# Overlapping layer 2 with layer 3 and layer 3 with layer 4 in a four-layer graph network

## The chip, the core and the metric

The kernel runs on one core of a Trainium2 chip. TensorE (PE) multiplies matrices out of SBUF into PSUM, ScalarE (ACT), VectorE (DVE) and GpSimd (POOL) work on whole tiles, and SyncE (SP) issues the DMAs. Each engine runs its own instructions strictly in order, and engines wait for each other only through semaphores. The metric is the device time of one execution in microseconds (us); smaller is better.

## The reference

Four layers run one after the other on 32 graphs of 256 nodes with 384 features each. The code counts the layers from 0, the text from 1: layer 3 is `n == 2`, layer 4 is `n == 3`.

```python
x = _layernorm(x + _L0_gnn_ref(x, adj, Wq, bq, Wk, bk, Wv, bv, beta))   # 12 heads, masked by adj
x = _layernorm(x + _L1_gnn_ref(x, adj, Wq, Wk, Wv, bv, Wo, bo))         # 12 heads, scores + adj, then @ Wo.T
x = _layernorm(x + _L2_gnn_ref(x, adj, Wl, bl, Ws, bs, Wr, br, ln_w, ln_b))
x = _layernorm(x + _L3_gnn_ref(x, adj, adj, Wq, Wk, Wv, bv, Wo, bo))    # as layer 2, scores + 2 adj

# layer 3 runs this twice, with weights of its own each time
u = einsum('bid,bjd->bij', h, h) / temper
delta = softmax(u) * adjacency_matrix
attn = delta / (sum(delta) + 1e-10)
hl, hs, hr = h @ wl.T + b_l, h @ ws.T + b_s, h @ wr.T + b_r
ctx = (attn * upper) @ hl + diag(attn)[..., None] * hs + (attn * lower) @ hr
h = relu((ctx - mean) / sqrt(var + LN_EPS) * g + beta)
```

## The kernel before

All work is in fp32 accuracy: each operand of a projection is a pair of fp32r tiles, high (written by ACT, `L_w_hi`) and low (what is left, by DVE, `L_w_lo`), and `parts3` multiplies three terms for each of three chunks of 128 features, nine matmuls in all.

**Layers 1, 2 and 4** are written as halves, `half(i, b, prev, cur, nxt, later)`, one per graph, two in a turn of a loop over 16 pairs. A half has 12 steps, one per head. In it the heads of graph `2i+b` are scored (`scores`, L956), shifted by the adjacency (`L_shifted`, L1423, DVE), exponentiated (ACT, L1214), transposed (`probsT`, L983) and multiplied by the values (L1016), POOL folds the shifted scores for a check on zero rows (L818, L823), the graph after it is projected to keys, queries and values in eight uses of two PSUM banks (`proj`), and the graph after that is turned (`TURNED`, transposes at L894, parts `L_xT`). The projected keys and queries (`L_kq_parts`) are spread by twelve DMAs of SP into `L_kq_stack` (L681) before they can be scored. The output of a graph follows one and two halves later: `L_rz_wide`, `L_onT`, then two output projections in layers 2 and 4, the sum with the residual in `y`, its statistics, POOL's `rstd` and DVE's apply (L1361).

**Layer 3** is written as units, `unit(i, u, this, nxt, ...)`, one per graph and sub-layer. A unit transposes its input (L1074), takes 18 matmuls of scores, finishes the unit before it on PE (`att<-L_hp,L_dT`, L1097), multiplies six products (`PRODUCTS`) in two banks, and between the fourth and the fifth transposes the edges (`L_delta`, L1108) and the input of the next unit. DVE turns edges into `L_dT`, and normalises the unit before (`normalise`, L1530 to L1550). ACT moves each product to `L_hp`, POOL adds its bias (L848). Units of sub-layer 2 need the normalised `L_h` of sub-layer 1; the order of units keeps one of another graph between the two, but for the first and the last pair.

**Between layers.** Layer 2 is joined to layer 1: its first halves are interleaved step by step with layer 1's last ones. The other two changes of layer are not: the last half of layer 2 is drained, ACT waits for the last `y` and splits all six matrices of layer 3 (`prepare`, L1157, with DVE's L1311), SP loads ten bias rows and the last two matrices, and then unit 0 starts. In the same way, after the last unit of layer 3, ACT and DVE split four matrices of layer 4 (24 high parts, 24 low ones) and graph 0 is turned and projected with nothing beside it. `select` sets the semaphore counts of a layer, so that code of two layers can be written in any order.

Tiles of layer 3 lie in the same memory as tiles of the others: in the kernel before they overlap `L_edge`, `L_kq_parts`, `L_kq_stack` and `L_shifted`.

Of the kernel before, what the change touches and what calls it, by code (L numbers as in the profile page):

```python
# [139 lines left out]
class Layer:  # L140


    def __init__(self, n):
        self.n = n
        self.attn = n != 2
        self.joined = n == 1
# [74 lines left out]
    def alloc_units(self, sb):  # L221
# [3 lines left out]
        self.norms = [*self.norms, Norm(sb, n + "sub_")]  # L225
        self.h = sb(n + "h", [P, T, D])
        self.hp = sb(n + "hp", [P, 3, T, D])
        self.rows = sb(n + "rows", [P, SUBS, 5, D])
        self.e, self.delta = sb(n + "e", [P, QT, N]), sb(n + "delta", [P, QT, N])
        self.dT = sb(n + "dT", [P, 6, P])  # L230
        self.rowmax, self.negmax = sb(n + "rowmax", [P, QT]), sb(n + "negmax", [P, QT])
        self.total, self.dsum = sb(n + "total", [P, QT]), sb(n + "dsum", [P, QT])
        self.diag, self.rdel = sb(n + "diag", [P, T]), sb(n + "rdel", [P, T])
        self.scr = sb(n + "scr", [P, P])
        self.c = sb(n + "c", [P, QT, D])
# [39 lines left out]

SPLITS = {(0, 5): (0, 0), (0, 6): (0, 1), (0, 7): (0, 2), (0, 8): (1, 0), (0, 9): (1, 1), (0, 10): (1, 2),
# [20 lines left out]
def halves(eng, L, half, following, start_leads):  # L297

    if not L.joined:
        drain(half(-1, 0, False, False, False, True))
        drain(half(-1, 1, False, False, True, True))
        drain(half(0, 0, False, True, True, True))
        drain(half(0, 1, True, True, True, True))
# [5 lines left out]
    if not following:  # L311
        for steps in ends:
            drain(steps)
        return
# [23 lines left out]
def units(eng, unit):  # L338

    def pair(i, before, last):
# [7 lines left out]
        for u, (this, nxt) in enumerate(zip(order, following), 1):  # L352
            unit(i, u, this, nxt, before, last, u == hurried, u - 1 == hurried)
            before, last = this, before

    unit(0, 0, (0, 0), (0, 1), None, None, False, False)
    pair(0, (0, 0), None)
    with eng.Fori(1, PAIRS - 1) as i:
        pair(i, (1, -1), (0, 0))
    pair(PAIRS - 1, (1, -1), (0, 0))  # L360
    unit(PAIRS, 1, None, None, None, (1, -1), False, False)
# [34 lines left out]
def build(nc, x_in, adj_in, w, out):  # L396
    ctx = ExitStack()
    with ctx:
# [37 lines left out]
        x_full = sem("x_full")  # L436
        x_hi = sem("x_hi")
# [59 lines left out]
        alloc(layers[2].alloc_units)  # L497

        def enter(L):
# [5 lines left out]
            if L.attn:  # L505
                for s in stacked:
                    s.per = 16 * 3 * len(STACKS[L.proj])
                x_full.per = x_hi.per = x_split.per = TURNS
# [65 lines left out]
        def run(eng, program, start_leads):  # L574
# [3 lines left out]
            for L, (prepare, body) in zip(layers, parts):  # L578
                select(L.n)
                if not L.joined:  # L580
                    prepare()
                if not L.attn:
                    body()
                    continue
                halves(eng, L, body, parts[L.n + 1][1] if L.joins else None, start_leads)
# [6 lines left out]
        def _(sp):  # L592
# [3 lines left out]
            def program(L):  # L596
# [37 lines left out]
                def load_next(b):  # L634

                    sp.wait_ge(stored[b].h, stored[b].at(of_parity(PAIRS, b), 0))
                    sp.dma_start(L.x[:, 0:QT, :], dst_x[b][0]).then_inc(x_loaded[b].h, 16)
                    sp.dma_start(L.adj[:, 0:QT, :], adj_v[b][0]).then_inc(adj_loaded[b].h, 16)

                def prepare():  # L640
                    if L.n == 0:
                        load(0, 0)
                        for k in range(end):
                            load_matrix(k)
# [1042 lines left out]
```

## Time and profile before

| | us |
|---|---|
| median of 3 runs | 3643.57 |
| lowest and highest run | 3642.39, 3646.05 |
| the profiled execution | 3645.6 |
| its span, first to last instruction | 3643.9 |

| engine | busy us | share of the span |
|---|---|---|
| PE | 3510.1 | 96% |
| DVE | 2944.6 | 81% |
| ACT | 2395.8 | 66% |
| POOL | 1928.6 | 53% |

The page counts PE's busy time over all layers. The changes of layer are found in its 40 slices, where PE's digit falls and ACT's share changes: layer 2 ends near 1640 us, layer 3 near 2760 us. At a change, the row that counts is the one with idle time before it: the number in brackets is how long the engine stood, and the name behind the arrow is what ended it. Where the arrow says "issue", no releaser was found.

### The profile page before, as it was taken

What the parts mean: (1) busy time and instruction counts of PE and PEld (TensorE: products, weight loads), DVE (VectorE), ACT (ScalarE), POOL (GpSimd) and SP (SyncE); (2) the same over time, 40 slices, a digit from 0 to 9 for tenths busy, and PEclk for the clock granted to TensorE, in tenths of its full rate; (3) what the DMA queues carried; (4) which work ended last, traced back from release to release, by engine and by line L of the source; (5) the groups of instructions that cost most, each with busy time, mean ns of one, the idle gap of its engine ahead of it and who ended that gap; (6) DMA issues with size and microseconds to landing.
All of it is one profiled execution on the core that took longest, in us unless ns stands there. A gap on an engine that the chain in (4) does not pass through costs nothing. (4 is left out here: it accounts for less than half of the span.)

```text
span 3643.9 us, 100596 instructions
## 1 busy us (share of the span) xinstructions
PE 3510.1 (96%) x26752; PEld 3128.3 (86%) x26752; DVE 2944.6 (81%) x10104; ACT 2395.8 (66%) x7672; POOL 1928.6 (53%) x2700
## 2 busy tenths in 40 slices
PE   7999999999999999986999999999997999999998
PEld 6888888888888888876988889888886889888886
DVE  5888888888787787775888888888886878787877
ACT  5888888888888888872322223232324888888886
POOL 2222222237666676762545445454444667667765
PEclk9999999999999999997999999999998999999999
DMA  5555555555556555542001101101103555556563
GB/s 155 141 150 149 149 149 149 149 144 143 134 121 138 118 138 125 127 101 91 29 31 35 35 24 35 35 25 38 31 24 87 123 136 125 137 122 140 121 141 82
DMA packets 204177, 376.00 MB, mean 103 GB/s; under 512 B 31664, under 2 KB 138416, under 8 KB 203952
## 3 DMA queue, kind: packets, MB, share of 16 engines
q1 hardware_dynamic: 203952, 373.81, 41.4%
q14 instruction: 183, 1.50, 0.1%
q8 instruction: 42, 0.69, 0.1%
HBM read 96.87 MB, written 50.33 MB: 40 GB/s over the span
## 5 line engine op out<-in xcount | busy, mean ns | idle before, releaser
L1214 ACT ACTIVATE L_probs<-L_shifted,L_negmax 128x256 f32<-128x256 f32 x2304 | 1149.0, 505 | 93.2 <-DVE L_negmax L1423 87.0
L1423 DVE CUSTOM_DVE_ANT_0 L_shifted<-scores,L_edge 128x256 f32<-128x256 f32 x2304 | 877.2, 420 | 378.8 <-PE scores L956 265.2
L818 POOL TENSOR_TENSOR L_fold<-L_shifted 128x256 f32<-128x256 f32 x768 | 598.4, 779 | 424.2 <-DVE L_negmax L1423 355.6
L983 PE MATMUL probsT<-ident,L_probs 128*128 128x128 f32 x4608 | 697.9, 273 | 6.5 <-ACT L_pT L1227 4.2
L848 POOL TENSOR_TENSOR L_hp<-L_hp,L_rows 128x384 f32<-128x384 f32 x384 | 409.9, 1075 | 440.9 <-ACT L_hp L1273 436.7
L1227 ACT ACTIVATE L_pT<-probsT 128x512 f32<-128x512 f32 x960 | 563.3, 587 | 28.8 <-PE probsT L983 28.6
L983 PEld LDWEIGHTS probsT<-ident,L_probs 128*128 128x128 f32 x4608 | 533.7, 140 | 15.5 <-issue 7.1
L956 PE MATMUL scores<-L_kq_stack 96*128 96x256 f32 x2304 | 504.4, 300 | 16.9 <-DMA L_kq_stack<-L_kq_parts 9.5
L884 PE MATMUL proj<-L_w_hi,L_xT_odd 128*128 128x384 f32 x1728 | 490.7, 349 | 0.9 <-ACT L_hp L1273 0.7
L884 PE MATMUL proj<-L_w_hi,L_xT 128*128 128x384 f32 x1728 | 488.3, 348 | 2.3 <-DVE L_w_lo L1311 1.9
L1273 ACT ACTIVATE L_hp<-proj 128x384 f32<-128x384 f32 x384 | 188.4, 491 | 456.9 <-PE proj L884 456.4
L1214 ACT ACTIVATION_READ_ACCUMULATOR L_probs<-L_shifted,L_negmax 128x1 f32 x2304 | 452.1, 196 | 0.0
L956 PEld LDWEIGHTS scores<-L_kq_stack 96*128 96x128 f32 x2304 | 362.7, 191 | 64.1 <-DVE L_negmax L1423 50.2
L823 POOL TENSOR_TENSOR L_folded<-L_fold 128x128 f32<-128x128 f32 x768 | 358.1, 466 | 108.8 <-POOL L_fold L818 3.2
L884 PE MATMUL proj<-L_xT,L_w_hi 128*128 128x256 f32 x1728 | 346.8, 297 | 7.2 <-DVE L_kq_parts L1373 4.7
L884 PE MATMUL proj<-L_xT_odd,L_w_hi 128*128 128x256 f32 x1728 | 346.5, 296 | 3.0 <-DVE L_kq_parts L1373 0.7
L884 PEld LDWEIGHTS proj<-L_w_hi,L_xT_odd 128*128 128x128 f32 x1728 | 315.3, 188 | 28.3 <-issue 18.9
L884 PEld LDWEIGHTS proj<-L_w_hi,L_xT 128*128 128x128 f32 x1728 | 315.6, 188 | 25.9 <-issue 18.5
L1016 PE MATMUL att<-L_pT,L_v 128*32 128x256 f32 x4608 | 310.1, 387 | 0.1
L884 PEld LDWEIGHTS proj<-L_xT,L_w_hi 128*128 128x128 f32 x1728 | 269.3, 192 | 31.4 <-issue 19.7
L884 PEld LDWEIGHTS proj<-L_xT_odd,L_w_hi 128*128 128x128 f32 x1728 | 268.7, 191 | 28.4 <-issue 18.9
L884 PE MATMUL proj<-L_w_lo,L_xT 128*128 128x384 f32 x864 | 290.5, 336 | 0.0
(117 smaller groups left out, 7192.8 us busy)
## 6 DMA issues: line engine op xcount, KB each, us to landing
L_kq_stack<-L_kq_parts SPq DMA_DIRECT2D x768, 192.0 KB, 4.0
L_kq_stack<-L_kq_parts SPq DMA_DIRECT2D x768, 96.0 KB, 2.2
x_after<-y SPq DMA_DIRECT2D x96, 384.0 KB, 2.7
x_tiles<-x_after SPq DMA_DIRECT2D x96, 384.0 KB, 3.2
adj_tiles<-adj SPq DMA_DIRECT2D x128, 256.0 KB, 3.4
x_tiles<-x SPq DMA_DIRECT2D x32, 384.0 KB, 3.1
out<-y SPq DMA_DIRECT2D x32, 384.0 KB, 4.2
stage<-L_gnn_Wk SPq DMA_DIRECT2D x3, 576.0 KB, 9.2
```

The lines of the kernel that those rows point to most:

```text
L818: g_.tensor_tensor(L.fold[:], L.shifted[:, h % NSH, :, 0:N // 2], L.shifted[:, h % NSH, :, N // 2:N], ALU.add).then_inc(fold_half.h, 1)
L823: g_.tensor_tensor(L.folded[:, h % FOLDS, :, :], L.fold[:, :, 0:FOLDED], L.fold[:, :, FOLDED:2 * FOLDED], ALU.add).then_inc(fold_done.h, 1)
L848: g_.tensor_tensor(hp, hp, L.rows[:, this[0], m, :], ALU.add).then_inc(hp_ready.h, 1)
L884: mm = t_.matmul(ps, lhsT(a, c), rhs(b, c), start=n == 0, stop=n == len(terms) - 1)
L956: mm = t_.matmul(sc_ps[h % 2][:, N * q:N * q + N], L.kq_stack[:, b, j, 1, c, P * q:P * q + P], L.kq_stack[:, b, j, 0, c, :], start=True, s ...
L983: mm = t_.transpose(pt_ps[h % 2][:, N * kt + P * q:N * kt + P * q + P], L.probs[:, h % NPB, q, P * kt:P * kt + P], ident[:])
L1016: mm = t_.matmul(ps[HD * k:HD * k + HD, 0:N], L.v[:, QT * nb + kt, HD * hh:HD * hh + HD], L.pT[:, (H * nb + hh) % NPT, kt, :], start=kt == ...
L1214: ins = a_.activation(L.probs[:, s % NPB, q, :], L.shifted[:, s % NSH, q, :], ACT.Exp, scale=-1.0, bias=L.row_of(L.negmax, b, s, q), accum ...
L1227: a_.activation(L.pT[:, (H * (n % GP) + h) % NPT, :, :].rearrange("p k n -> p (k n)"), pt_ps[h % 2][:], ACT.Copy).then_inc(pt_act.h, 1)
L1273: a_.activation(L.hp[:, m, QT * (u % 2) + q, :], proj_ps[k % 2][:, 0:D], ACT.Copy).then_inc(proj_act.h, 1)
L1423: ins = v_.tensor_tensor_reduce(L.shifted[:, h % NSH, q, :], sc_ps[h % 2][:, N * q:N * q + N], L.edge[:, QT * (n % GP) + q, :], 1.0, FMAX, ...
```

## The change

**Layer 2 to 3.** The high parts of layer 3's first three matrices are split in ACT's steps 0 to 8 of layer 2's last scored half (graph 31), the low ones one step later on DVE (`split_at`, `SPLIT_AHEAD`). The other three follow at the ends of units 0 and 1 (`UNIT_SPLITS`). Unit 0 becomes a generator with one stop, before its edges: its first part is written ahead of layer 2's last half (the two output projections of graph 31 and their normalisation), its second part behind it. The input of graphs 0 and 1 is loaded in layer 2's last two scored halves. Biases of layer 3 (`rows`) and its `c` now lie in `L_pT` and `L_probs`, and the remaining tiles of layer 3 lie over `L_kq_stack` alone, so that `L_edge` and `L_kq_parts` stay free.

**Layer 3 to 4** (`change`). Layer 4's three first matrices are split at the ends of units of the last pair and before one unit's `L_dT`. Graph 0 of layer 4 is turned before unit 3 of the last pair; steps 0 to 6 (PE) or 0 to 7 (other engines) of its first half, with the six key and query projections, run behind unit 3; unit 4, steps up to 10, the last unit and step 11 follow. Its fourth matrix is split in steps 0 to 2.

New waits: SP for `heads_full` before the bias loads, for `kept`, `edge_ready` and `x_turned` before the early loads, and for `att_free` before the second stack of layer 4; PE for `x_split` before unit 3's scores and for the low parts of a matrix at its first product; ACT for layer 2's last projection before the first split.

```diff
+SPLIT_AHEAD = 3
 def split_at(L, i, b, s):
-    return SPLITS.get((b, s)) if L.joined and isinstance(i, int) and i < 0 else None
+    if L.joined and isinstance(i, int) and i < 0 and (b, s) in SPLITS:
+        return (L.n, *SPLITS[b, s])
+    if L.leads and isinstance(i, int) and (i, b) == (PAIRS - 1, 1) and 0 <= s < SPLIT_AHEAD * KC:
+        return (L.n + 1, *divmod(s, KC))
+    if L.resumes and isinstance(i, int) and (i, b) == (-1, 1) and 0 <= s < KC:
+        return L.n, SLOTS - 1, s
+    return None
+UNIT_SPLITS = {(HIGH, 0, 0): ((0, 3),), (HIGH, 0, 1): ((0, 4), (0, 5)),
+               (LOW_END, 0, 0): ((0, 3),), (LOW_END, 0, 1): ((0, 4), (0, 5)),
+               (HIGH, PAIRS - 1, 1): ((1, 0), (1, 1), (1, 2)),
+               (LOW_MIDDLE, PAIRS - 1, 3): ((1, 0),), (LOW_END, PAIRS - 1, 3): ((1, 1), (1, 2))}
...
-        for steps in ends:
+        for steps in ends[:3]:
             drain(steps)
+        if L.leads:
+            first = following()
+            next(first)
+            drain(ends[3])
+            drain(first)
+        else:
+            drain(ends[3])
...
+def change(last_units, half, steps_before):
+    next(last_units)
+    drain(half(-1, 0, False, False, False, True))
+    next(last_units)
+    start = half(-1, 1, False, False, True, True)
+    for _ in range(steps_before):
+        next(start, None)
+    next(last_units)
+    for _ in range(steps_before, H - 1):
+        next(start, None)
+    drain(last_units)
+    drain(start)
...
-                    if not L.attn:
-
-                        pe.wait_ge(w_lo.h, w_lo.base + KC * len(L.mats))
...
+                    if this and done and isinstance(i, int) and i == PAIRS - 1:
+
+                        pe.wait_ge(x_split.h, x_split.base + TURNS)
...
+                            if isinstance(i, int) and i == 0 and u in (0, SUBS) and q == 0:
+
+                                pe.wait_ge(w_lo.h, w_lo.base + KC * (3 * s + m + 1))
...
+                            elif of != L.n and m == c == 0 and L.leads:
+
+                                act.wait_ge(proj_full.h, proj_full.at(graph(PAIRS - 1, 1), PROJ_USES))
...
+                    if L.leads and isinstance(i, int) and i == PAIRS - 1:
+
+                        wait_apart(sp, kept, kept.at(graph(i, b), 1))
+                        wait_apart(sp, edge_ready, edge_ready.at(graph(i, b), 1))
+                        wait_apart(sp, x_turned, x_turned.at(graph(i, b), TURNS))
+                        load_next_x(b)
+                        load_next_adj(b)
...
+                def first_unit_of():
+                    select(L.n)
+
+                    sp.wait_ge(heads_full.h, heads_full.base)
+                    load_biases()
+                    for k in range(first + STAGES, end):
+                        load_matrix(k)
+                    yield
```

PE at the end of layer 2, before: the turn of graph 31's weights is followed by its output projections, and only then by unit 0 (`probsT<-ident,x_tiles` is the input of graph 0).

```order
L1041 MATMUL att<-ident,L_rz_wide 128x128 x6
L884 MATMUL att<-L_w_hi,L_onT 128x384
L884 MATMUL att<-L_w_lo,L_onT 128x384
...
L1074 MATMUL probsT<-ident,x_tiles 128x128 x6
L884 MATMUL scores<-L_xT 128x256 x18
```

The same place now: unit 0's transposes, scores and four products stand first.

```order
L1162 MATMUL att<-ident,L_rz_wide 128x128 x6
L1197 MATMUL probsT<-ident,x_tiles 128x128 x6
L999 MATMUL scores<-L_xT 128x256 x18
...
L999 MATMUL att<-L_w_hi,L_onT 128x384
L999 MATMUL att<-L_w_lo,L_onT 128x384
...
L1241 MATMUL att<-ident,L_delta 128x128 x4
L1197 MATMUL probsT<-ident,x_tiles 128x128 x6
```

The 18 matmuls of graph 31's output have moved between unit 0's fourth product and its edges.

DVE at the end of layer 3, before, from the last `L_dT` on (`L_c` is the context of the unit that is being finished):

```order
L1633 COPY L_dT<-att 128x128
L1530 SCALAR_TENSOR_TENSOR L_c<-L_c,L_sub_mv,L_rows 128x384 x2
...
L1361 TENSOR_SCALAR y<-y,L_out_mv,L_out_rstd 128x384 x2
L1305 SCALAR_TENSOR_TENSOR L_w_lo<-stage,L_w_hi 128x128 x18
L1311 SCALAR_TENSOR_TENSOR L_w_lo<-stage,L_w_hi 128x384 x6
L1373 TENSOR_TENSOR L_xT<-proj,L_xT 128x512
L1373 TENSOR_TENSOR L_xT<-proj,L_xT 128x256
L1373 TENSOR_TENSOR L_kq_parts<-proj,L_kq_parts 128x256 x6
```

The same place now (`L_probs` holds that context):

```order
L1453 SCALAR_TENSOR_TENSOR L_w_lo<-stage,L_w_hi 128x128 x9
L1789 TENSOR_TENSOR L_dT<-att,behind 128x128
...
L1459 SCALAR_TENSOR_TENSOR L_w_lo<-stage,L_w_hi 128x384 x4
L1523 TENSOR_TENSOR L_kq_parts<-proj,L_kq_parts 128x256
...
L1523 TENSOR_TENSOR L_kq_parts<-proj,L_kq_parts 128x256 x4
L1682 SCALAR_TENSOR_TENSOR L_probs<-L_probs,L_sub_mv,L_pT 128x384 x2
...
L1544 TENSOR_TENSOR L_v<-proj,L_v_bias 128x384
L1523 TENSOR_TENSOR L_xT_odd<-proj,L_xT_odd 128x512
```

The weights and the six keys and queries now stand ahead of the two units' normalisations, and value and turned parts between them; the last normalisation still stands before the first `L_shifted` of layer 4.

## Rows read from the trace of the kernel before

**Rows 1.** Busy time by stretch: start:end, length, busy us (instructions) per engine, clock, DMA.
```profile
1640.00:1660.00 20.00, 2.89 (x10) 2.46 (x8) 9.18 (x20) 5.07 (x12) 0.88 (x2) 0.59 0.57 194
```
**Rows 2.** Timeline of PE, layer 2 to 3: start, us, engine, line, operation, tiles, [idle before].
```profile
1632.82 0.87 PE L1041 MATMUL att<-ident,L_rz_wide 128*128 128x128 f32 x6 [1.92 <-DVE L_rz_wide L1481]
...
1642.45 0.44 PE L884 MATMUL att<-L_w_hi,L_onT 128*128 128x384 f32 x1
1665.49 1.52 PE L1074 MATMUL probsT<-ident,x_tiles 128*128 128x128 f32 x6 [22.59 <-issue]
1668.54 4.21 PE L884 MATMUL scores<-L_xT 128*128 128x256 f32 x18 [1.54 <-DVE L_xT L1373]
...
1679.21 0.60 PE L1108 MATMUL att<-ident,L_delta 128*128 128x128 f32 x4
...
1683.45 2.31 PE L884 MATMUL scores<-L_xT_odd 128*128 128x256 f32 x18
...
1705.06 4.21 PE L884 MATMUL scores<-L_xT 128*128 128x256 f32 x18 [1.65 <-DVE L_xT L1373]
```
**Rows 3.** Timeline of ACT, layer 2's last scored half and the split behind it.
```profile
1614.23 0.51 ACT L1214 ACTIVATE L_probs<-L_shifted,L_negmax 128x256 f32<-128x256 f32 x1 [1.69 <-DVE L_negmax L1423]
...
1646.60 5.07 ACT L1157 ACTIVATE L_w_hi<-stage 128x384 fp32r<-128x384 f32 x12 [10.84 <-DVE y L1361]
```
**Rows 4.** Timeline of DVE, layer 2 to 3.
```profile
1635.84 0.95 DVE L1373 TENSOR_TENSOR L_onT<-L_rz_wide,L_onT 128x768 fp32r<-128x768 f32 x1
...
1645.70 0.87 DVE L1361 TENSOR_SCALAR y<-y,L_out_mv,L_out_rstd 128x384 f32<-128x384 f32 x2 [1.23 <-POOL L_out_rstd L807]
1647.15 5.71 DVE L1311 SCALAR_TENSOR_TENSOR L_w_lo<-stage,L_w_hi 128x384 fp32r<-128x384 f32 x12 [0.59 <-ACT L_w_hi L1157]
...
1681.05 1.08 DVE L1373 TENSOR_TENSOR L_xT_odd<-probsT,L_xT_odd 128x256 fp32r<-128x256 f32 x3
...
1703.91 1.09 DVE L1373 TENSOR_TENSOR L_xT<-probsT,L_xT 128x256 fp32r<-128x256 f32 x3 [1.44 <-ACT L_xT L1255]
```
**Rows 5.** Timeline of DVE, layer 2's start, where its splits run beside heads.
```profile
760.95 1.32 DVE L1311 SCALAR_TENSOR_TENSOR L_w_lo<-stage,L_w_hi 128x384 fp32r<-128x384 f32 x1
```
**Rows 6.** Timeline of PE, layer 3 to 4.
```profile
2727.89 1.38 PE L1074 MATMUL probsT<-ident,L_h 128*128 128x128 f32 x6 [3.17 <-DVE L_h L1543]
2730.72 4.21 PE L884 MATMUL scores<-L_xT_odd 128*128 128x256 f32 x18 [1.44 <-DVE L_xT_odd L1373]
...
2763.61 1.12 PE L894 MATMUL proj<-ident,x_tiles 128*128 128x128 f32 x4 [10.99 <-DVE y L1361]
...
2788.66 0.73 PE L956 MATMUL scores<-L_kq_stack 96*128 96x256 f32 x4 [1.43 <-DMA L_kq_stack<-L_kq_parts]
```
**Rows 7.** Timeline of DVE, layer 3 to 4.
```profile
2745.61 0.29 DVE L1628 TENSOR_TENSOR L_dT<-att,behind 128x128 f32<-128x128 f32 x1 [1.08 <-PE att L1108]
...
2746.81 1.14 DVE L1530 SCALAR_TENSOR_TENSOR L_c<-L_c,L_sub_mv,L_rows 128x384 f32<-128x384 f32 x2
2747.87 1.90 DVE L1535 SCALAR_TENSOR_TENSOR L_c<-L_c,L_sub_rstd,L_rows 128x384 f32<-128x384 f32 x2
...
2758.16 1.14 DVE L1535 SCALAR_TENSOR_TENSOR L_c<-L_c,L_sub_rstd,L_rows 128x384 f32<-128x384 f32 x2
...
2762.69 0.87 DVE L1361 TENSOR_SCALAR y<-y,L_out_mv,L_out_rstd 128x384 f32<-128x384 f32 x2 [1.23 <-POOL L_out_rstd L807]
2764.33 3.73 DVE L1305 SCALAR_TENSOR_TENSOR L_w_lo<-stage,L_w_hi 128x128 fp32r<-128x128 f32 x18 [0.78 <-ACT L_w_hi L1153]
...
2770.96 0.69 DVE L1373 TENSOR_TENSOR L_xT<-proj,L_xT 128x512 fp32r<-128x512 f32 x1
...
2783.28 0.42 DVE L1373 TENSOR_TENSOR L_kq_parts<-proj,L_kq_parts 128x256 fp32r<-128x256 f32 x1 [0.65 <-ACT L_kq_parts L1200]
...
2789.36 0.42 DVE L1423 CUSTOM_DVE_ANT_0 L_shifted<-scores,L_edge 128x256 f32<-128x256 f32 x1 [3.04 <-PE scores L956]
```
**Rows 8.** Timeline of ACT, layer 4's first scored half.
```profile
2797.04 0.38 ACT L1200 ACTIVATE L_kq_parts<-proj 128x256 fp32r<-128x256 f32 x1 [4.28 <-DMA L_kq_stack<-L_kq_parts]
```

More of the change, by code:

```diff
@@ L335, in same_bank, with unit_0 @@
     return None
+def unit_0(unit):
+    return unit(0, 0, (0, 0), (0, 1), None, None, False, False)
 def units(eng, unit):
@@ L482, in build @@
             L.joins = n + 1 < len(layers) and layers[n + 1].joined
+            L.leads = n + 1 < len(layers) and layers[n + 1].follows
         weights = [sb(f"L_w_{part}", [P, SLOTS, KC, D], F32R) for part in ("hi", "lo")]
@@ L717, in all_units @@
                     pair(0)
+                    for k in range(end, min(end + STAGES, len(all_mats))):
+                        load_matrix(k)
                     with sp.Fori(1, PAIRS - 2) as i:
@@ L1274, in unit @@
                                       ACT.Copy).then_inc(proj_act.h, 1)
+                    for of, m in split_in(i, u, HIGH):
+                        if m == SLOTS - 1:
+                            act.wait_ge(att_full.h, att_full.base)
+                        for c in range(KC):
+                            split(layers[L.n + of], m, c)
                 def all_units():
-                    units(act, unit)
-                return prepare, half if L.attn else all_units
-            run(act, program, (True, True, True, True))
+                    return units(act, unit)
+                return (prepare, half) if L.attn else (lambda: unit_0(unit), all_units)
+            run(act, program, (True, True, True, True), 8)
         @block.vector
@@ L1520, in half @@
                         if part:
-                            split(*part)
+                            split(layers[part[0]], *part[1:])
                         yield
@@ L1621, in unit @@
                             v_.reciprocal(L.rdel[:, t:t + 1], L.dsum[:, q:q + 1]).then_inc(d_step.h, 1)
+                    yield
+                    select(L.n)
+                    for of, m in split_in(i, u, LOW_MIDDLE):
+                        for c in range(KC):
+                            split(layers[L.n + of], m, c)
                     if this:
@@ L1641, in unit @@
                         normalise(i, chain, before)
+                    for of, m in split_in(i, u, LOW_END):
+                        for c in range(KC):
+                            split(layers[L.n + of], m, c)
                 def all_units():
-                    units(dve, unit)
-                return prepare, half if L.attn else all_units
-            run(dve, program, (False, False, True, True))
+                    return units(dve, unit)
+                return (prepare, half) if L.attn else (lambda: unit_0(unit), all_units)
+            run(dve, program, (False, False, True, True), 8)
 def kernel(**inputs):
```

278 lines of the change are left out of this document (173 added, 105 removed).

## The prediction, made before the changed kernel had run

> **What bounds the kernel now.** I read the page first: PE is busy 96% of the span. The rest is gathered at the changes of layer, and there I read the windows, then the timelines of PE, DVE and ACT side by side. In the window that follows layer 2, PE works 2.89 of 20 us and its granted clock is 0.59, a mean of its two levels, 1.2 and 2.4 GHz [rows 1]. The timeline of PE shows why: after graph 31's output projections end at 1642.9, nothing runs for 22.6 us, until unit 0's transposes [rows 2]. The chain in between is one behind the other: the last `y` on DVE and POOL (to 1646.6), the first four matrices (ACT and DVE, in step), the wait for two more matrices, their split, unit 0 [rows 3, 4]. Unit 1's scores start only at 1683.45. At the change to layer 4, PE stands 11.0 us and does little until the first scores at 2788.66; here DVE and ACT are the chain: DVE finishes two units (2746.8 to 2763.6), splits four matrices, and then follows the projections [rows 6, 7]. Inside the layers PE is the bound, and the change leaves those loops alone. So I ask one thing at each change: at which time does DVE or PE reach the first piece of work after which both kernels do the same?
>
> **First handover, layer 2 to 3.** I keep the clock of the trace. The yardstick is the start of unit 1's scores, 1683.45 [rows 2].
> - Unit 0's transposes follow the turn directly (1632.82 + 0.87). Their subtraction on DVE comes behind the low part of `L_onT`, which ends at 1636.8, and takes 1.1 [rows 4]. Unit 0's scores start at 1637.9.
> - From scores to edges unit 0 took 1679.21 - 1668.54 = 10.7 [rows 2]; the four products are over at 1648.6. That holds 4.0 us of scores at the lower clock, as before.
> - The 18 matmuls of the output projection follow. Unit 0's 36 of the same shape took 6.7 (1672.5 to 1679.2) at the full clock, so 18 take 3.4: 1652.0. Before they took 6.1 (from the end of the low part at 1636.8 to 1642.9) at the lower one; that they now fall into a busy stretch is a gain of 2.7 inside this sum.
> - DVE now has graph 31's normalisation ahead of unit 0's `L_dT`. From the projection's end to the end of apply it took 1646.6 - 1642.9 = 3.7 [rows 2, 4]: 1655.7. This is the new wait: `L_dT` and the next unit's input are queued behind POOL's rstd, and PE's unit 1 waits for them. PE hides 3.9 us of it with edges, transposes and two products, then stands about 1.
> - `L_dT` and three subtractions took 2.3 (1679.8 to 1682.1) [rows 4]: unit 1's scores start at 1658.0, 25.4 earlier.
>
> What the moved splits cost. Nine high parts at 5.07/12 = 0.42 go to ACT, 3.8 in all, and nine low ones at 0.48 to DVE, 4.3 [rows 3, 4], in layer 2's last scored half. ACT has hardly a gap there, but for 1.69 behind DVE at 1614.23 [rows 3]. Followed step by step, that gap goes and the last head comes 2.3 later. Bounds: 1.0, if PE's and DVE's own slack take most, and 4.3, if none does. The split of the fourth matrix lies behind unit 0's last use of DVE and ends as unit 1's first scores do: nothing. The low parts of the last two, 6 x 0.48 = 2.9, stand between `L_h` and unit 2's input, where DVE has 1.44 idle [rows 4]: 1.4 on the path, and the lower clock of that scores row [rows 2] stays as it is. The bias loads and two matrices are issued behind graph 30's store, well before the units that need the matrices; POOL, the first to need biases, has all of unit 0's products to add them in. The early loads of x and adj sit in SP's queue ahead of graph 31's stack, as those of every turn of the loop do: nothing. Sum: 25.4 - 2.3 - 1.4 = **21.7**.
>
> **Second handover, layer 3 to 4.** The yardstick is the first `L_shifted`, 2789.36 [rows 7].
> - Graph 0's transposes go into PE's 3.17 us of idle before unit 3 [rows 6]. But DVE must subtract 512 and 256 columns (0.69 and 0.42) [rows 7] before unit 3's input, and PE waits for the first before it can transpose for the second, then unit 3's own. I take 0.9 late (0 if it all hides, 2.2 if each hop counts).
> - One matrix's low parts (half of 3.73, 1.9) come ahead of `L_dT`, where DVE is idle 1.08 [rows 7]: 0.8. `L_dT` is done at 2746.8 + 1.7 = 2748.5.
> - Two more matrices: 1.9 + 1.4, to 2751.8. ACT's high parts of all three, about as long as DVE's low ones (5.2), stand behind unit 1, where the timeline leaves ACT more than half idle.
> - Unit 3's last product ends near 2749.5, and PE begins keys at once. A use takes 1.07 (0.42 + 0.65) [rows 7]; DVE has three more low parts in between. The sixth subtraction ends at 2758.2 (2755.5 if DVE alone set it, 2759 with PE's waits for banks).
> - DVE finishes the two units. Before: 2746.8 to 2763.6, 16.8 [rows 7]. The pair of operations that took 1.90 beside POOL's biases took 1.14 without them [rows 7], and POOL is quiet now: 15.2 with two such pairs. Value and turned part of graph 1 add 1.2: 2774.6.
> - The stack's DMAs are out at 2758.2; they took 4.9 from the sixth subtraction to the first scores (2783.7 to 2788.66) [rows 6, 7], so they are there at 2763.1, behind the DVE chain.
>
> The first `L_shifted` is at 2774.6, 14.8 earlier. After it ACT stood 4.28 for that stack's last DMA [rows 8]; this goes, but PE had other work in it and gains about 0.7. Sum: **15.5**.
>
> **Total** 37.2. The profiled execution was 3645.6 (span 3643.9), 0.06% above the median; from the median 3643.6 comes **3606.4**.
>
> **Two rules against the rows.** DVE's subtractions for the weights follow each other at 0.48 [rows 4], but one beside POOL's folds took 1.32 [rows 5], and the pair above took 1.90 against 1.14 [rows 7]. The Trainium skill, SBUF: State Buffer, section "Who interferes with whom", says that DVE with two inputs in SBUF and GpSimd lock one pair of ports against each other for a whole instruction. By that rule, the trace agrees, and splits beside POOL's folds are dear; this is the second rival. The scores behind waits of 1.44 to 1.65 run at 4.21 instead of 2.31 [rows 2, 6]. The Trainium skill, TensorE: Matmul & The Clock Gate, Part 1, has it that the slow state is the default and activity lifts it; it would let new short waits cost clock as well, which is the first rival.
>
> **Rivals.**
> 1. The clock falls in new waits. Unit 1's scores follow a wait of 1.1, and then cost 4.21 - 2.31 = 1.9 more; output projections at the lower clock cost 2.7 more. For it: 1.44 was enough in front of unit 3; against it: PE is dense just before. Time 3606.4 + 4.6 = 3611.
> 2. The splits are paid in full. Nine low parts at 1.32 instead of 0.48 add up to 7.6 to DVE, of which its idle time takes about half, so 4 more: 3610.
> 3. More is gained: the scores of units 0 and 3 each take 4.21 at the lower clock [rows 2, 6]. If PE, now busier ahead of both, keeps the upper one, each takes 2.31, and 3.8 is saved: 3603.
> 4. The second handover gives nothing. It fails if DVE's two normalisations, now queued behind six subtractions that wait for PE, wait in turn for POOL or PE, so that the first `L_shifted` stays at 2789; this takes 15 us of new waits on DVE: 3622. POOL's queue has only one `L_edge` more, so little speaks for it.
> 5. Slower: layer 3's loop pays for its new places. `c` and the bias rows lie in other tiles, and all 64 units read them. 0.6 us per unit would cost 38, and from there the kernel is slower: at 0.7 it takes 3651. Nothing in the rows has SBUF addresses setting a time; the PE order inside the loop is the same.
>
> **How the numbers follow.** Forecast (3603 to 3609) 0.52, rival 1 0.16, rival 2 0.13, rival 3 0.13, rival 4 0.04, rival 5 0.02. The bounds of the costs are 3.3 for the splits, 2.2 for unit 3, 3.5 for the sixth subtraction, not all on one side. The range 3600 to 3615 holds the first four cases but for their tails, 0.82. 0.2% is 7.3 us, about what a measurement of this kernel can tell from no change. Faster by more than that has 0.96, within it 0.02, slower 0.02.
>
> **What would show it.** In the trace after: unit 0's scores about 31 us ahead of where they were, and unit 1's 23 us; the last head of layer 2 some 2 us late; no wait of PE above 6 us at either change; ACT's wait for the stack in layer 4's first half gone; DVE without a gap from the sixth subtraction to the first `L_shifted`; layer 3's loop at the same time per unit. Wrong would be: output projections at the lower clock, low parts over 1 us in the last half, or DVE waiting in the last two units for more than 2 us.

## The result, and the profile after

| us | before | changed |
|---|---|---|
| median | 3643.70 (4 runs) | 3614.43 (4 runs) |
| lowest and highest | 3642.39, 3646.05 | 3611.47, 3616.80 |
| the profiled execution | 3645.6 | 3611.47 |
| its span | 3643.9 | 3609.7 |

The changed kernel takes 0.9922 of the time, 95% interval 0.9908 to 0.9936. It is 29.3 us faster where 37.2 were predicted. 3614.43 lies inside the range, near its upper end, but 0.9922 of the time before is 3615.3, just outside. So the direction is right and about 8 us are missing. Two things are asked below: did the handovers give what was worked out, and where are the 8 us?

**The first handover** came out as worked out. The window that read 2.89 us of PE and a clock of 0.59 [rows 1]:

```profile
1640.00:1660.00 20.00, 17.73 (x100) 17.15 (x100) 8.78 (x35) 4.69 (x14) 5.81 (x7) 0.91 0.58 181
```

The timeline of PE there, for [rows 2]; lines of the program have new numbers, L1162 is the turn of graph 31's output, L1197 a unit's transposes, L999 `parts3`:

```profile
1636.39 0.87 PE L1162 MATMUL att<-ident,L_rz_wide 128*128 128x128 f32 x6 [1.91 <-DVE L_rz_wide L1631]
1637.10 0.82 PE L1197 MATMUL probsT<-ident,x_tiles 128*128 128x128 f32 x6
1641.46 3.06 PE L999 MATMUL scores<-L_xT 128*128 128x256 f32 x18 [3.54 <-issue]
...
1651.49 0.34 PE L999 MATMUL att<-L_w_hi,L_onT 128*128 128x384 f32 x1
...
1654.45 0.34 PE L999 MATMUL att<-L_w_hi,L_onT 128*128 128x384 f32 x1
1655.53 0.63 PE L1241 MATMUL att<-ident,L_delta 128*128 128x128 f32 x4 [0.74 <-DVE y L1604]
...
1661.09 2.42 PE L999 MATMUL scores<-L_xT_odd 128*128 128x256 f32 x18 [1.16 <-DVE L_xT_odd L1523]
...
1684.08 3.79 PE L999 MATMUL scores<-L_xT 128*128 128x256 f32 x18 [2.33 <-DVE L_xT L1523]
```

The 22.59 us of idle time are gone. Graph 31's projections run from 1651.49 to 1654.79, 3.3 us at the upper clock, and the new wait ahead of unit 1's scores is 1.16 us. DVE shows what it hangs on, graph 31's normalisation behind POOL's rstd:

```profile
1657.98 0.87 DVE L1511 TENSOR_SCALAR y<-y,L_out_mv,L_out_rstd 128x384 f32<-128x384 f32 x2 [1.62 <-POOL L_out_rstd L913]
```

**The second handover.** PE, DVE and ACT of the changed kernel, for [rows 6 to 8]; L1453 and L1459 are DVE's low parts, L1573 is `L_shifted`:

```profile
2712.39 4.18 PE L999 MATMUL scores<-L_xT_odd 128*128 128x256 f32 x18 [1.70 <-issue]
```
```profile
2726.79 3.42 DVE L1453 SCALAR_TENSOR_TENSOR L_w_lo<-stage,L_w_hi 128x128 fp32r<-128x128 f32 x9
...
2731.14 0.27 DVE L1794 COPY L_dT<-att 128x128 f32<-128x128 f32 x1
2731.34 1.89 DVE L1453 SCALAR_TENSOR_TENSOR L_w_lo<-stage,L_w_hi 128x128 fp32r<-128x128 f32 x9
...
2740.83 0.42 DVE L1523 TENSOR_TENSOR L_kq_parts<-proj,L_kq_parts 128x256 fp32r<-128x256 f32 x1 [0.77 <-ACT L_kq_parts L1333]
2741.27 1.15 DVE L1682 SCALAR_TENSOR_TENSOR L_probs<-L_probs,L_sub_mv,L_pT 128x384 f32<-128x384 f32 x2
2742.33 1.14 DVE L1687 SCALAR_TENSOR_TENSOR L_probs<-L_probs,L_sub_rstd,L_pT 128x384 f32<-128x384 f32 x2
...
2755.96 0.87 DVE L1511 TENSOR_SCALAR y<-y,L_out_mv,L_out_rstd 128x384 f32<-128x384 f32 x2 [1.23 <-POOL L_out_rstd L913]
2756.74 0.42 DVE L1573 CUSTOM_DVE_ANT_0 L_shifted<-scores,L_edge 128x256 f32<-128x256 f32 x1
```
```profile
2760.76 0.38 ACT L1333 ACTIVATE L_kq_parts<-proj 128x256 fp32r<-128x256 f32 x1 [0.63 <-PE proj L999]
```

The first `L_shifted` stands at 2756.74 instead of 2789.36. DVE is busy without a gap from the sixth subtraction to it, but for the 1.23 behind the last rstd, and ACT's wait of 4.28 for the stack [rows 8] is gone.

**Where the time went.** Stretch by stretch between events that both traces have. "Unit n" stands for the start of `att<-L_hp,L_dT` in unit n, where PE finishes the unit before:

| stretch | before | changed | gained | predicted |
|---|---|---|---|---|
| start to graph 29's turn | 1590.20 | 1590.98 | -0.8 | 0 |
| to graph 31's turn | 42.62 | 45.41 | -2.8 | -2.3 |
| to unit 2 | 76.24 | 51.31 | 24.9 | 24.0 |
| to unit 3 | 17.46 | 16.58 | 0.9 | 0 |
| to unit 62, "the loop" | 984.35 | 987.66 | **-3.3** | 0 |
| to the first `L_shifted` | 78.49 | 64.80 | 13.7 | 14.8 |
| to layer 4's first turn | 35.66 | 33.35 | 2.3 | 0.7 |
| to the end | 818.88 | 819.61 | -0.7 | 0 |
| sum | 3643.9 | 3609.7 | 34.2 | 37.2 |

Here 34.2 are gained, 4.9 more than in the medians, since the profiled execution of before lay above its median and that of the changed kernel was the fastest of its four. The two handovers and the stall of ACT alone give 39.0 where 37.2 were predicted. What is missing is in the places that the change "leaves alone". PE at units 55 to 57, inside layer 3's loop, first the kernel before:

```profile
2577.89 4.03 PE L1097 MATMUL att<-L_hp,L_dT 128*128 128x384 f32 x12
...
2594.39 4.03 PE L1097 MATMUL att<-L_hp,L_dT 128*128 128x384 f32 x12
...
2610.88 4.03 PE L1097 MATMUL att<-L_hp,L_dT 128*128 128x384 f32 x12
```

and the changed one:

```profile
2575.22 4.03 PE L1225 MATMUL att<-L_hp,L_dT 128*128 128x384 f32 x12
...
2591.72 4.03 PE L1225 MATMUL att<-L_hp,L_dT 128*128 128x384 f32 x12
...
2608.30 4.03 PE L1225 MATMUL att<-L_hp,L_dT 128*128 128x384 f32 x12
```

16.50 and 16.49 us before, 16.50 and 16.58 now. With the same matmuls in the same order and no wait, every second unit is 0.09 longer (16.50 to 16.58 on average). The 29 of them between unit 3 and unit 62 make 2.5 of the loop's 3.3 us. These are the units whose input is `L_xT`, sub-layer 2. I took the starts of their `L_w_lo` matmuls, one in three, over 28 such units. In the kernel before, three matmuls in a row take 517 to 521 ns, but for two places of 526 and 527. In the changed one they take 520 to 523 where `L_w_hi` and `L_w_lo` hold the matrix (number 3, counted from 0), and up to 532 where `L2_w_hi` and `L2_w_lo` hold it (numbers 4 and 5). The fourth product of such a unit reads matrix 5; from its first `L_w_lo` to its last it is 1.04 us before and 1.05 now:

```profile
2586.63 0.34 PE L884 MATMUL proj<-L_w_lo,L_xT 128*128 128x384 f32 x1
...
2587.67 0.34 PE L884 MATMUL proj<-L_w_lo,L_xT 128*128 128x384 f32 x1
```
```profile
2600.49 0.34 PE L999 MATMUL proj<-L_w_lo,L_xT 128*128 128x384 f32 x1
...
2601.54 0.34 PE L999 MATMUL proj<-L_w_lo,L_xT 128*128 128x384 f32 x1
```

Of the tiles that these products read, exactly these two lie elsewhere: `L2_w_hi` started at byte 156864 of a partition and now starts at 157216, and `L2_w_lo` moved by the same 352 bytes, because the small tiles of layer 3 were put ahead of them. The shared tiles `L_kq_stack`, `L_kq_parts`, `L_edge` and `L_shifted` changed their order as well, and each of them now stands 352 bytes past where it stood modulo 512. `L_hp` and `L_dT` of layer 3 moved too, but the matmuls that read them take 4.03 in both kernels. (The last of layer 3's own tiles, `L_dT` and `L_scr`, reach past `L_kq_stack` into `L_shifted`, so not all of them lie over the first alone.)

### The profile page after: what moved, and what is told of

It is laid out like the page before. It is cut to its first block and busy times, and to the rows that moved or that the text cites. A ratio compares the mean times of both kernels' runs of the same rounds, so it can differ in the third digit from the quotient of the medians.

```text
span 3609.7 us, 100616 instructions
## 1 busy us (share of the span) xinstructions
PE 3511.3 (97%) x26752; PEld 3128.2 (87%) x26752; DVE 2945.5 (82%) x10104; ACT 2395.6 (66%) x7672; POOL 1929.1 (53%) x2700
## 5 line engine op out<-in xcount | busy, mean ns | idle before, releaser
L1573 DVE CUSTOM_DVE_ANT_0 L_shifted<-scores,L_edge 128x256 f32<-128x256 f32 x2304 | 877.1, 420 | 379.7 <-PE scores L1075 269.1
L954 POOL TENSOR_TENSOR L_hp<-L_hp,L_pT 128x384 f32<-128x384 f32 x384 | 410.8, 1078 | 432.8 <-ACT L_hp L1417 415.1
L1102 PEld LDWEIGHTS probsT<-ident,L_probs 128*128 128x128 f32 x4608 | 534.1, 141 | 13.3 <-issue 7.1
L999 PE MATMUL proj<-L_w_hi,L_xT 128*128 128x384 f32 x1728 | 491.9, 351 | 5.7 <-DVE L_v L1544 3.7
L999 PE MATMUL proj<-L_w_hi,L_xT_odd 128*128 128x384 f32 x1728 | 490.1, 348 | 1.5 <-ACT L_hp L1417 1.3
L999 PE MATMUL proj<-L_xT,L_w_hi 128*128 128x256 f32 x1728 | 346.5, 297 | 7.6 <-DVE L_kq_parts L1523 5.3
L999 PE MATMUL proj<-L_xT_odd,L_w_hi 128*128 128x256 f32 x1728 | 347.1, 297 | 2.0 <-DVE L_xT_odd L1523 0.4
L999 PEld LDWEIGHTS proj<-L_w_hi,L_xT 128*128 128x128 f32 x1728 | 317.8, 189 | 29.6 <-issue 18.5
L999 PEld LDWEIGHTS proj<-L_w_hi,L_xT_odd 128*128 128x128 f32 x1728 | 315.3, 188 | 28.8 <-issue 18.5
L999 PEld LDWEIGHTS proj<-L_xT,L_w_hi 128*128 128x128 f32 x1728 | 269.0, 192 | 33.9 <-issue 18.3
L999 PEld LDWEIGHTS proj<-L_xT_odd,L_w_hi 128*128 128x128 f32 x1728 | 269.4, 192 | 26.9 <-issue 18.5
L999 PE MATMUL proj<-L_w_lo,L_xT 128*128 128x384 f32 x864 | 292.1, 338 | 0.0
```

The lines of the kernel that those rows point to most:

```text
L954: g_.tensor_tensor(hp, hp, L.rows[:, this[0], m, :], ALU.add).then_inc(hp_ready.h, 1)
L999: mm = t_.matmul(ps, lhsT(a, c), rhs(b, c), start=n == 0, stop=n == len(terms) - 1)
L1102: mm = t_.transpose(pt_ps[h % 2][:, N * kt + P * q:N * kt + P * q + P], L.probs[:, h % NPB, q, P * kt:P * kt + P], ident[:])
L1573: ins = v_.tensor_tensor_reduce(L.shifted[:, h % NSH, q, :], sc_ps[h % 2][:, N * q:N * q + N], L.edge[:, QT * (n % GP) + q, :], 1.0, FMAX, ...
```

## The experiments

Every ratio is to the kernel before, run on the same chip. "The loop" is the stretch from unit 3 to unit 62 of the table: 984.35 before, 987.66 changed.

### Does the address cost it?

c1 adds one unused tile to the changed kernel:

```diff
         layers[2].alloc_small(sb)
+        sb("gap", [P, 40])
```

> The changed kernel with an unused tile of 160 bytes ahead of the tiles that layers 1, 2 and 4 share with layer 3, so that L2_w_hi and L2_w_lo (matrices 4 and 5 of layer 3), L_kq_stack, L_kq_parts, L_edge and L_shifted have the addresses of the kernel before, taken modulo 512. In the changed kernel's trace every second unit of layer 3 takes 16.58 us (16.49 before), and what is longer there are the matmuls that read matrices 4 and 5: 524 to 532 ns for three instead of 520. Theory A, the address: those units are back at 16.50 (below 16.53), layer 3's loop is 2.5 to 3 us shorter than in the changed kernel, the median about 3611.5. Rival B, the new neighbours in time or memory (context in L_probs, biases in L_pT): 16.58 stays, the median stays at 3614.4.

Measured: 3604.56, ratio 0.9896 (0.9879 to 0.9913). The loop is back at 984.16, its units with `L_xT` take 16.49 on average (those of the changed kernel 16.58), and three matmuls with matrices 4 and 5 take 519 to 521 ns. Two units of it, the second with `L_xT`:

```profile
2567.90 4.03 PE L1226 MATMUL att<-L_hp,L_dT 128*128 128x384 f32 x12
...
2584.41 4.03 PE L1226 MATMUL att<-L_hp,L_dT 128*128 128x384 f32 x12
...
2600.89 4.03 PE L1226 MATMUL att<-L_hp,L_dT 128*128 128x384 f32 x12
```

Theory A holds for the loop; the median fell by more than it promised.

c2 has `[P, 8]` there, 32 bytes.

> The changed kernel with an unused tile of 32 bytes at the same place: matrices 4 and 5 then start at a multiple of 64 bytes, as before, but not at the same place modulo 128. Theory A1, multiples of 64 bytes decide: the units with matrices 4 and 5 take 16.50 us. Theory A2, a larger period decides: they stay at 16.54 to 16.58. Rival B (no address decides): 16.58.

Measured: 3609.55 in its one run, the units with `L_xT` 16.53, the loop 987.88. Matrix 4 is back at 520 ns, matrix 5 is not (529 to 531). Both now start at a multiple of 64 bytes, and they lie 4608 bytes apart, nine times 512. So neither the remainder to 64 nor the one to 512 decides alone; the rule behind it stays open.

c3 is the other direction, the kernel before with the gap alone:

```diff
         layers[1].alloc_late(sb)
+        sb("gap", [P, 88])
```

> The kernel before with an unused tile of 352 bytes ahead of the shared tiles, so that matrices 4 and 5 lie exactly where the changed kernel has them; nothing else is changed, and L_c and L_rows are where they were. Theory A, the address: every second unit of layer 3 now takes 16.58 us instead of 16.49, and the span is 2.5 to 3 us longer than the 3643.9 of before. Rival B: 16.49 stays.

Measured: units at 16.58 and 16.50, the loop 987.51, 3.2 longer. This kernel has nothing of the change but the place: `L2_w_hi` at 157216, and the shared tiles 352 bytes up, in their old order. Two of its units (L1098 is its line for [rows 6]'s L1097):

```profile
2580.14 4.03 PE L1098 MATMUL att<-L_hp,L_dT 128*128 128x384 f32 x12
...
2596.72 4.03 PE L1098 MATMUL att<-L_hp,L_dT 128*128 128x384 f32 x12
...
2613.22 4.03 PE L1098 MATMUL att<-L_hp,L_dT 128*128 128x384 f32 x12
```

The context in `L_probs` and the biases in `L_pT`, rival 5's own suspects, have no part in it: c1 keeps both and is fast, c3 has neither and is slow.

### How much does it cost in all?

The unaltered changed kernel was run again twice (k0, r2), and c3 and c1 were timed beside it (r1, r3).

> The changed kernel, unaltered, for its time beside the variants on the same chip and for a second profile. If the 3.3 us that layer 3's loop lost are a property of the kernel, every second unit takes 16.58 us again and the loop from unit 2's to unit 63's products lasts 987.7 (984.35 before); the median is 3612 to 3615. If they were chance of one execution, the loop is at 984.4 here.

Measured: 3614.04, ratio 0.9921 (0.9908 to 0.9935); the loop 986.80, and 16.58 for the units with `L_xT`. The loss is the kernel's.

> The kernel before with the 352 bytes of c3, now timed. What is open: the traces give 3.2 us to the address in layer 3's loop, but the medians of c1 and v1 lie 9 to 10 us under those of the changed kernel, where 3.3 and 5.8 were expected. Theory X, the address costs more than layer 3's loop shows: the kernel before with this gap is 7 to 10 us slower than without. Theory Y, the rest is chance of few executions: 3 to 4 us slower.

> The changed kernel, unaltered, as the other end of the comparison with r3 and r4 on the same chip: 3612 to 3616 by both theories.

> The changed kernel with the 160 bytes of c1. Theory X (the address costs more than the loop shows): 7 to 10 us under r2, about 3605. Theory Y (chance): 3 to 5 us under r2, about 3610.

Measured: r1 3649.20, ratio 1.0023 (1.0014 to 1.0032), 8.0 us slower than the 3641.23 beside it (5 to 12 by the interval); its loop is 988.48. r2 3614.95, ratio 0.9928 (0.9914 to 0.9942). r3 3604.22, ratio 0.9903 (0.9888 to 0.9918), 10.7 us under r2 by the medians and 9 by the ratios. Those two intervals just touch, but no execution of the changed kernel (14 of them, 3609.91 to 3618.13) is as short as the longest with the gap (8, up to 3608.31). Theory X holds: the place costs 8 to 11 us, and layer 3's loop is only some 3 of them. So I parted the tiles: s1 moves layer 3's own by 160 bytes, s2 those of layers 1, 2 and 4.

```diff
     def alloc_units(self, sb, other):
         n = "L2_"
+        sb(n + "gap", [P, 40])
...
     def alloc_early(self, sb):
+        sb("L_gap", [P, 40])
```

(the first for s1, the second for s2)

> The changed kernel with the 160 bytes ahead of layer 3's own tiles alone; L_kq_stack, L_kq_parts, L_edge and L_shifted, which layers 1, 2 and 4 use, stay where the changed kernel has them. r3 with both moved was 10.7 us faster than r2; layer 3's loop is 3 of that. Theory P, layer 3's tiles carry 3 us and those of the other layers the rest: this is 3 us under the changed kernel (3612 on the chip of r2), its ratio to before 0.992; the loop is at 984.5 to 985. Theory Q, layer 3's tiles carry all: about 3605, ratio 0.990.

> The changed kernel with the 160 bytes ahead of the tiles of layers 1, 2 and 4 alone; matrices 4 and 5 of layer 3 stay where the changed kernel has them. Theory P: layer 3's loop stays at 987 and the rest gets 5 to 7 us faster, about 3608, ratio 0.991. Theory Q: 3615, ratio 0.993.

Measured: s1 3610.07, ratio 0.9912 (0.9898 to 0.9925), the loop 984.58. s2 3612.06, ratio 0.9912 (0.9899 to 0.9926), the loop 986.81. Neither alone gives the 0.9903 of both, and each is better than the changed kernel's 0.9928 and 0.9921. That speaks for theory P, though the intervals overlap, and so the shares are not exact. In the traces a small piece of the other layers' part shows at one place. Groups of lines, PE's weight loads of the key and query projections over 700 us of layer 4, first r2, then s1 (both with the new place of `L_kq_parts`, and the two with the longest waits):

```profile
L999 PEld LDWEIGHTS proj<-L_xT,L_w_hi 128*128 128x128 f32 x468 | 72.6, 190 | 8.8 <-issue 4.9 <-DVE L_kq_parts L1523 3.7
```
```profile
L1000 PEld LDWEIGHTS proj<-L_xT,L_w_hi 128*128 128x128 f32 x468 | 72.6, 190 | 8.1 <-issue 4.9 <-DVE L_kq_parts L1524 2.7
```

and s2, r3 (both with the old one):

```profile
L1000 PEld LDWEIGHTS proj<-L_xT,L_w_hi 128*128 128x128 f32 x468 | 72.5, 190 | 7.1 <-issue 4.9 <-DVE L_kq_parts L1524 1.4
```
```profile
L1000 PEld LDWEIGHTS proj<-L_xT,L_w_hi 128*128 128x128 f32 x468 | 72.4, 189 | 7.1 <-issue 5.3 <-DVE L_kq_parts L1524 1.0
```

PE stands 2.7 to 3.7 us for `L_kq_parts` here with the new place, 1.0 to 1.4 with the old. Over all the traces it is 1.3 to 3.7 with the new place (nine, 2.0 on average) and 0.4 to 1.4 with the old (six, 0.95). So about 1 us of this half of the projections goes with the place. Where the rest of the 8 to 11 us is spent no trace shows: it is spread thinner than single traces, which scatter by 2 us per layer, can tell.

### What did the order give, and what did the splits cost?

h1 writes unit 0 wholly behind layer 2's last half:

```diff
-            first = following()
-            next(first)
             drain(ends[3])
-            drain(first)
+            drain(following())
```

> The changed kernel with the whole of unit 0 written behind layer 2's last half; all splits stay where the change put them. It tells what of the first handover's 22 us comes from the order and what from the splits made ahead. Theory 1: graph 31's projections run at the lower clock from 1639.6 to 1645.8, DVE normalises to 1649.5 and then makes unit 0's input, its scores start at 1650.6, and from there to unit 1's scores it takes 14.9 as in the kernel before: 1665.5, that is 4.4 us later than in the changed kernel (1661.1); the median is 3619. Rival: the 9 to 10 us by which unit 0's scores come later (1641.5 to 1651) stay whole, because the changed kernel hides the normalisation under unit 0: unit 1's scores at 1671, the median 3624.

Measured: 3617.37, ratio 0.9930 (0.9913 to 0.9946). Its PE:

```profile
1635.74 0.87 PE L1160 MATMUL att<-ident,L_rz_wide 128*128 128x128 f32 x6 [1.91 <-DVE L_rz_wide L1629]
1639.77 0.69 PE L997 MATMUL att<-L_w_hi,L_onT 128*128 128x384 f32 x1 [3.15 <-DVE L_onT L1521]
1645.29 0.82 PE L1195 MATMUL probsT<-ident,x_tiles 128*128 128x128 f32 x6
1650.23 4.18 PE L997 MATMUL scores<-L_xT 128*128 128x256 f32 x18 [4.12 <-issue]
...
1665.08 2.31 PE L997 MATMUL scores<-L_xT_odd 128*128 128x256 f32 x18
```

From the turn to unit 1's scores it is 29.3 (24.7 in the changed kernel), 4.6 more where theory 1 said 4.4. So of the first handover's 22 us the interleaving is 4.6. The rest stays when it is taken back, and so belongs to the other parts of the change together, which were not tried one by one: the matrices split, and biases and inputs loaded, before layer 2 ends.

h2 takes the nine splits out of the half and puts them behind unit 0's input:

```diff
-SPLIT_AHEAD = 3
+SPLIT_AHEAD = 0
...
                     if this and (done or u == 0):
                         begin_unit(u)
+                    if isinstance(i, int) and i == u == 0:
+                        for m in range(3):
+                            for c in range(KC):
+                                split(L, m, c)
```

(the same on ACT, behind a wait for layer 2's last projection)

> The changed kernel with the nine splits taken out of layer 2's last scored half; they stand in unit 0, right behind its input, on ACT and DVE. Theory 1: the splits in the half are what makes layer 2's last turn 2.8 us late, so it comes back to 42.6 to 43.0 after the one of graph 29 (45.4 in the changed kernel, 42.6 before), and in unit 0 they cost nothing: ACT has 3.4 us and DVE 1.5 and 6.2 us idle there, product 2 needs its matrix at 1646.1 and has it at 1645.7. From the last turn to unit 1's scores it stays 24.7, all later work comes 2.4 to 2.8 us earlier. Rival: they only move, DVE's row maxima and with them the edges come 2.8 later and the 24.7 grow to 27.5; nothing is gained. Rival 2: the half is late for another reason (unit 0's loads on the DMA queue): the 45.4 stay.

Measured: 3606.67 in its one run. Graph 31's turn comes 42.33 after graph 29's, and unit 0's scores stay 5.07 behind the turn and unit 1's 19.48 behind those (19.46 to 19.8 in the changed kernel's three traces):

```profile
1630.04 0.87 PE L1162 MATMUL att<-ident,L_rz_wide 128*128 128x128 f32 x6 [2.52 <-DVE L_rz_wide L1638]
...
1635.11 3.79 PE L999 MATMUL scores<-L_xT 128*128 128x256 f32 x18 [3.54 <-issue]
...
1654.59 2.41 PE L999 MATMUL scores<-L_xT_odd 128*128 128x256 f32 x18 [1.03 <-DVE L_xT_odd L1530]
```
```profile
1635.86 3.36 DVE L1466 SCALAR_TENSOR_TENSOR L_w_lo<-stage,L_w_hi 128x384 fp32r<-128x384 f32 x7
```

The splits were the tail's delay of 2.8 us, and in unit 0 they are nearly free: from the turn to unit 1's scores it is 24.6 here, 24.5 and 25.4 in the other two traces with the splits there, and 24.5 to 24.9 in those of the changed kernel. Over all traces graph 29's and graph 31's turns lie 42.3 to 43.0 apart in the kernel before and with its gap, 45.0 to 47.1 in the ten traces with the splits in the half (two of them above 45.5), and 42.3 to 44.0 in the three without. Seven splits in a row take 0.48 each here. In the changed kernel's half, DVE's low parts took 0.55 to 1.08, two of the nine being:

```profile
1614.87 0.55 DVE L1459 SCALAR_TENSOR_TENSOR L_w_lo<-stage,L_w_hi 128x384 fp32r<-128x384 f32 x1
...
1622.78 1.08 DVE L1459 SCALAR_TENSOR_TENSOR L_w_lo<-stage,L_w_hi 128x384 fp32r<-128x384 f32 x1
```

### The second handover in another order

h3 calls `change` with 0 steps ahead of unit 4, on all engines:

> The changed kernel with layer 4's six key and query projections written behind the products of the last unit (att<-L_hp,L_dT) and the last but one finishing of DVE, instead of ahead of them. In the changed kernel DVE waits 2.3 us in all for PE between the six subtractions, with 15.5 us of finishing still to do. Theory 1, DVE sets the end there: with 8 us of finishing first, these gaps close and the first L_shifted of layer 4 comes 1.5 to 2.5 us earlier (62.4 to 63.3 us after unit 63's products, 64.8 in the changed kernel), median about 3612. Theory 2, the stack's DMAs set it: the sixth subtraction is 4 to 5 us later (2745.5 instead of 2741.2), SP's twelve DMAs took 10.35 us to be issued, so the first scores come at 2756 or later and the first L_shifted at 67 or more; median about 3617.

Measured: 3615.03, ratio 0.9919 (0.9903 to 0.9934). From unit 62 to the first `L_shifted` it is 69.35, against 64.4 to 64.8 in the changed kernel's three traces. Theory 1 is wrong, and theory 2 has the number but not the mechanism:

```profile
2735.09 4.14 PE L1225 MATMUL att<-L_hp,L_dT 128*128 128x384 f32 x12 [0.32 <-DVE L_dT L1794]
...
2747.88 0.80 PE L999 MATMUL proj<-L_xT,L_w_hi 128*128 128x256 f32 x2 [6.51 <-DVE L_kq_parts L1523]
...
2760.22 0.74 PE L1075 MATMUL scores<-L_kq_stack 96*128 96x256 f32 x4 [1.33 <-DMA L_kq_stack<-L_kq_parts]
```
```profile
2763.42 0.87 DVE L1511 TENSOR_SCALAR y<-y,L_out_mv,L_out_rstd 128x384 f32<-128x384 f32 x2 [1.24 <-POOL L_out_rstd L913]
2764.20 0.42 DVE L1573 CUSTOM_DVE_ANT_0 L_shifted<-scores,L_edge 128x256 f32<-128x256 f32 x1
```

PE stands 6.51 us behind its second projection, since DVE finishes a unit before it frees a bank. PE then falls to the lower clock, DVE waits for it in turn, and the chain still ends in DVE's finishing, not in the DMAs. The order of the change is the better one here. The median does not show the 5 us: 3615.03 beside 3614.04 for k0, whose single runs spread over 8 us.

### Both mends together

v1 and r4 are one kernel: c1's gap and h2's splits.

> The nine splits in unit 0 as in h2, and the 160 bytes of c1. If the address costs 3.3 us and the splits in the half 2.4 to 2.8, and both add up, it is 5.7 to 6.1 us faster than the changed kernel beside it: about 3608. Rival: the splits are free where they were, and it is 3.3 faster.

> v1 again, the 160 bytes and the nine splits in unit 0. Theory X: 2.5 us under r3, 10 to 12 under r2, about 3603. Theory Y: 5.5 to 6.5 under r2, about 3608.

Measured: 3603.81, ratio 0.9887 (0.9872 to 0.9902), and 3601.78, ratio 0.9891 (0.9876 to 0.9906). On the chip of r2 to r4 that is 39.5 us under before, 13.2 under the changed kernel and 2.4 under the gap alone. The last is what h2's trace says, but the two intervals overlap widely, so the times alone do not show it. v1 came out 4 us under the 3608 expected, by the part of the place's price that was not known then. The kernel with both beats the kernel before and the changed one.

## Why the prediction was off

**Right, first handover (21.7; measured 22.1 to unit 2, 23.0 to unit 3).** Unit 0's scores start 5.07 behind the turn (5.1 predicted). From there to the end of the projections it takes 13.3 (14.1; the scores took 3.06 instead of 4.21). Normalisation took 4.1 (3.7). Unit 1's scores are 24.7 behind the turn (25.2), after a wait of 1.16 ("about 1"). Unit 2's scores start 23.0 behind unit 1's, where it was 21.6: the low parts cost the 1.4 predicted, and 0.4 of it comes back as the scores take 3.79 instead of 4.21. One of the signs was off: unit 0's scores came 27 us ahead and not "about 31", which had left out its own 2.3 for the half.

**Right in mechanism, small in size.** The splits in the half cost 2.8, and 2.5 to 2.6 in k0 and r2 (2.3 predicted, bounds 1.0 and 4.3), and h2 shows that they are the cause. Their low parts took 6.3 together, against 4.3 in the forecast and 11.9 in rival 2, so that rival's mechanism is there but small; one of the nine took 1.08, which the prediction had named as a sign of being wrong. The 1.32 that the rival took for its price was misread: POOL did not fold beside it but added a residual (`res<-x_tiles,L_folded`, 760.85 to 763.14). It bit at another place. Nine low parts took 3.42 beside POOL's bias additions. The next nine took 1.89, and there it was POOL's one addition that took 4.23 instead of 1.02:

```profile
2730.16 1.02 POOL L954 TENSOR_TENSOR L_hp<-L_hp,L_pT 128x384 f32<-128x384 f32 x1 [0.90 <-ACT L_hp L1417]
2731.74 4.23 POOL L954 TENSOR_TENSOR L_hp<-L_hp,L_pT 128x384 f32<-128x384 f32 x1 [0.56 <-ACT L_hp L1417]
```

By the Trainium skill, SBUF — State Buffer, section "Who interferes with whom", DVE with two inputs in SBUF contends with a GpSimd instruction that reads SBUF. The trace agrees, at the cost now of one engine and now of the other. I had put 1.9 for the first nine. For the most part by these 1.5 us more, the sixth subtraction ends 2.0 later than predicted (49.3 behind unit 62 instead of 47.3). The finishing took 15.5 against 16.4, so the second handover gave 13.7 of 14.8.

**Mis-sized the other way.** The stall of ACT behind the stack was put at 0.7; layer 4's first turn comes 2.3 to 3.2 earlier behind the first `L_shifted`. That all of this is ACT's stall is argued, as no run takes it apart.

**The clock (rival 1)** decided nothing. The scores behind the 1.16 us took 2.42, at the upper clock (2.31 before), the projections 3.3. Rival 3's gain, the upper clock for the scores of units 0 and 3, came in part only: 3.06 for unit 0, and 4.18 for the last pair's unit 3, behind 1.70 us, as before.

**The step that failed** is the sentence under rival 5: "Nothing in the rows has SBUF addresses setting a time". The prediction asked whether other tiles are read, took `c` and the bias rows for the ones, and let the rival begin at 0.6 us per unit. It did not ask which tiles move because tiles ahead of them move. They were matrices 4 and 5 and four of the tiles that layers 1, 2 and 4 share. The price is 0.09 us in every second unit of layer 3, some 3 us in its loop, and by what is left about as much or more in the other layers: 8.0 us put into the kernel before (r1), 10.7 taken out of the changed one (r3). Why the place costs time stays open. The prediction's claim "the change leaves those loops alone" fell with it. Without that price the sum holds: c1 and r3, the change with the old addresses of these tiles modulo 512, are 37.9 and 37.0 us faster than before, and 37.2 was predicted.

Every other term came within 1 us but for the low parts beside POOL and ACT's stall, and these two nearly cancel. What was left out was a cost that no wait shows: half a per cent of every second unit.

## What to carry to other kernels

When a change moves or drops a tile, list which other tiles get a new address, and compare a unit of the loops that "aren't touched" to a hundredth of a microsecond; a gap of a few dozen bytes is a cheap trial. Where PE is busy for 3510 of 3644 us, 1% more on its matmuls would be 35 us, as much as both handovers gave. Work that must be done early goes where its engines idle anyway: the nine splits cost 2.8 us in the full half and next to nothing some microseconds later.

## What was not expected of the hardware

- A matmul that reads 384 columns of fp32 from SBUF takes 173 ns or, on average over three, 174 to 177 ns by where that tile lies, at the same clock, without any wait: three in 520 or in up to 532 ns. A shift by 32 bytes brought one matrix back and left the other. Whether it is the matmul's reading alone, or its meeting the accesses of other engines, was not tried. From matmul to matmul the changed kernel's steps go from 173 to 182 ns, and they follow each other in the same order in the second and in the fourth product of a unit, both with matrix 5, which speaks for PE's own reading.
- Not all of it follows the moved matrices. Matrix 1 lies where it lay, yet in the fifth product of the units with `L_xT_odd` three matmuls take 530 to 532 ns on average in every other kernel, with the gap or without, against 522 in the kernel before. That is worth some 0.01 us per unit.
- The Trainium skill, SBUF — State Buffer, section "SBUF: two separate sides", has it that on the engine side only the pair of ports shared by DVE and GpSimd causes contention, and PE waits for nobody. By it no other engine is behind the longer matmuls. No run here tests that; what the runs do show is that the place of a tile costs this kernel 8 to 11 us of 3610.
- Single executions of one kernel differ by 4 to 10 us (3609.9 to 3618.1 for the changed kernel). In the traces this is in layer 1 (815.4 to 821.2 us over sixteen traces) and in the turns of layer 3's loop, so a single run says little about 3 us; a stretch of its trace does.
